# A transformer block in fp32: values before projection on TensorE, with the copies and products around them reordered

### What does this kernel compute?

```python
# x: (16, 1024, 256); 16 heads of 16, windows of 64 tokens; w_gate, w_up, w_down: int8 range, hidden 768
def attn(x, w_attn, w_proj):
    q, k, v = split(einsum('btc,ec->bte', x, w_attn))          # per window and head
    att = softmax(einsum('bnihd,bnjhd->bnhij', q, k) / 4, -1)
    y = einsum('bnhij,bnjhd->bnihd', att, v)
    return einsum('btc,oc->bto', y, w_proj)
def ffn(x, w_gate, w_up, w_down):                              # weights times 1/127
    h = silu(x @ wg.T) * (x @ wu.T)
    return h @ wd.T
x = x + layernorm(attn(layernorm(x), w_attn, w_proj))
x = x + layernorm(ffn(layernorm(x), w_gate, w_up, w_down))
```

### What does the change do?

In each step, three orders change. TensorE makes group b's values before group c's projection (the values' wait for the end of up's third product moves with them). ScalarE copies the values out before it normalises x of group a, where the copy stood after the first exponentials. VectorE takes group e's third product with up before the low part of yT. Nothing else changes, and no work is added or left out.

```diff
@@ -478,6 +478,13 @@
                         pe.wait_ge(softmax_steps, count(c, 8, 6))
                     scores(0, 0)
                     scores(0, 1)
+                if b.live:
+                    if e.live:
+                        pe.wait_ge(glu_steps, count(e, 2 * HP, 6))
+                    elif c.live:
+                        pe.wait_ge(k_even_out, count(b, 1, 1))
+                        pe.wait_ge(k_odd_out, count(b, 1, 1))
+                    values()
                 if c.live:
                     pe.wait_ge(yT_lo_done, count(c, 1, 1))
                     if e.live:
@@ -486,12 +493,6 @@
                 if at_flag(s):
                     sum_low_sizes()
                 if b.live:
-                    if e.live:
-                        pe.wait_ge(glu_steps, count(e, 2 * HP, 6))
-                    elif c.live:
-                        pe.wait_ge(k_even_out, count(b, 1, 1))
-                        pe.wait_ge(k_odd_out, count(b, 1, 1))
-                    values()
                     pe.wait_ge(softmax_steps, count(b, 8, 2))
                     scores(1, 0)
                     scores(1, 1)
@@ -624,6 +625,8 @@
                     copy(yT_hi[:, :, :], yT_ps[:, :, :], yT_hi_done)
                 if e.live:
                     h_high(e, 2)
+                if b.live:
+                    values_out(b)
                 if a.live:
 
                     normalise("in", a, xn, x_sb[a.parity])
@@ -634,7 +637,6 @@
                     copy(attn_sb[:, :, :], split(turn0[:, :]), attn_out)
                 if b.live:
                     exponentials(b, 0)
-                    values_out(b)
                 if a.live:
                     act.wait_ge(xT_done, count(a, 1, 1))
                     copy(xT_hi[:, :, :], split(turn1[:, :]), xT_hi_done)
@@ -776,11 +778,11 @@
 
             def step(s):
                 f, a, b, c, e = s.shift(2), s.shift(1), s, s.shift(-1), s.shift(-2)
+                if e.live:
+                    times_up(e, 2, turn1[:, :])
                 if c.live:
                     dve.wait_ge(yT_hi_done, count(c, 1, 1))
                     low(yT_lo[:, :, :], yT_ps[:, :, :], yT_hi[:, :, :], yT_lo_done)
-                if e.live:
-                    times_up(e, 2, turn1[:, :])
                 if at_flag(s):
                     set_flag()
                 if b.live:
```

### Where does the old version spend its time?

One profiled execution on the slowest core, in us unless ns is written; L12 is line 12 of the kernel. 1 busy time (PEld: TensorE's weight loads), 2 busy tenths in 40 slices (PEclk: granted clock), 3 DMA queues, 4 the chain that ended last, 5 costly groups with the idle time before them and its releaser, 6 DMA issues.

```text
span 1507.2 us, 46511 instructions
## 1 busy us (share of the span) xinstructions
PE 1340.2 (89%) x17462; PEld 1238.9 (82%) x17462; DVE 1321.6 (88%) x2835; ACT 940.4 (62%) x1621; POOL 820.4 (54%) x905
## 2 busy tenths in 40 slices
PE   5799999999999999999999999999999999999984
PEld 4688888888888888888888888888888888888884
DVE  4588999999999999999999999999999999999883
ACT  5466666666666666666666666666666666666652
POOL 0255565555555556556556556556556556555553
PEclk8799999999999999999999999999999999999997
DMA  3111111111111111111111111011011111111110
GB/s 119 44 44 31 56 56 35 49 56 38 46 56 42 42 56 44 40 56 47 37 56 49 35 56 56 28 56 56 28 56 56 33 50 56 36 47 56 36 30 22
DMA packets 67443, 71.03 MB, mean 47 GB/s; under 512 B 7248, under 2 KB 58960, under 8 KB 67408
## 3 DMA queue, kind: packets, MB, share of 16 engines
q1 hardware_dynamic: 67408, 70.55, 15.4%
HBM read 20.19 MB, written 16.78 MB: 25 GB/s over the span
## 4 chain that ended last, share of the span: by engine, by line
PE 43%; DVE 22%; ACT 18%; issue 13%; POOL 1%; DVEq 1%; DMA 1%; ACTq 0%; SPq 0%; POOLq 0%
PE turn L377 21%; PE score_ps L377 9%; DVE probs L742 5%; PE turn L360 5%; DVE score_max L736 5%; PE pT_ps L418 5%; DVE h_sb L767 4%; ACT ffn_sb L581 4%; ACT probs L592 4%; PE yT_ps L431 3%; DVE prob_sum L749 3%; ACT hT_hi L576 3%; ACT yT_hi L576 2%; ACT v_stage L576 2%; ACT pT L576 2%
## 5 line engine op out<-in xcount | busy, mean ns | idle before, releaser
L298 POOL TENSOR_TENSOR probs<-probs,inv_sum 128x512 f32<-128x512 f32 x256 | 294.3, 1169 | 415.5 <-DVE inv_sum L754 415.5
L304 POOL TENSOR_TENSOR hT_lo<-h_sb,hT_hi 128x512 fp32r<-128x512 f32 x192 | 247.9, 1291 | 74.5 <-ACT hT_hi L576 74.4
L377 PE MATMUL turn<-wd_hi,hT_hi 128*128 128x256 f32 x768 | 188.9, 288 | 5.9 <-POOL hT_lo L304 5.9
L576 ACT ACTIVATE pT<-pT_ps 128x512 f32<-128x512 f32 x256 | 152.1, 594 | 56.5 <-PE pT_ps L418 56.5
L377 PE MATMUL turn<-wd_hi,hT_lo 128*128 128x256 f32 x768 | 183.3, 281 | 0.0
L749 DVE TENSOR_REDUCE prob_sum<-probs 128x16 f32<-128x1024 f32 x128 | 156.2, 1220 | 21.1 <-ACT probs L592 21.1
L576 ACT ACTIVATE hT_hi<-h_sb 128x512 fp32r<-128x512 f32 x192 | 120.7, 629 | 85.6 <-DVE h_sb L767 85.4
L418 PE MATMUL pT_ps<-ident,probs 128*128 128x128 f32 x1024 | 156.3, 275 | 7.5 <-POOL probs L298 6.0
L736 DVE TENSOR_REDUCE score_max<-score_ps 128x16 f32<-128x1024 f32 x128 | 155.3, 1213 | 4.3 <-PE score_ps L404 4.3
L742 DVE TENSOR_TENSOR probs<-score_ps,score_max 128x1024 f32<-128x1024 f32 x128 | 156.0, 1219 | 2.2
L377 PE MATMUL turn<-xT_hi,wa_hi 128*128 128x256 f32 x512 | 154.9, 303 | 2.1 <-DVE xT_lo L704 1.4
(11 more groups left out here) (144 smaller groups left out, 4289.5 us busy)
## 6 DMA issues: line engine op xcount, KB each, us to landing
x_sb<-in_L_attn_x_dram SPq DMA_DIRECT2D x64, 256.0 KB, 2.8
x_res<-x_sb SPq DMA_DIRECT2D x64, 256.0 KB, 2.3
v_sb<-v_stage SPq DMA_DIRECT2D x256, 64.0 KB, 2.0
out_dram<-out_sb SPq DMA_DIRECT2D x64, 256.0 KB, 2.2
wa_raw<-in_L_attn_w_attn_dram SPq DMA_DIRECT2D x1, 768.0 KB, 4.9
wg_int<-in_L_ffn_w_gate_dram SPq DMA_DIRECT2D x1, 768.0 KB, 7.4
wu_int<-in_L_ffn_w_up_dram SPq DMA_DIRECT2D x1, 768.0 KB, 9.2
wd_int<-in_L_ffn_w_down_dram SPq DMA_DIRECT2D x1, 768.0 KB, 10.5
```

What stands on the lines that cost most here:

```text
L298: pool.tensor_tensor(p[:, m], p[:, m], inv[:, m].unsqueeze(3).broadcast_to([P, 4, 2, WIN]), ALU.mult).then_inc(probs_scaled, 1)
L304: pool.tensor_tensor(hT_lo[:, j, :, :], h_sb[:, j, :].rearrange("p (b t) -> p b t", b=2), hT_hi[:, j, :, :].bitcast(f32), ALU.subtract).th ...
L377: mm = pe.matmul(out_ap, x, y, start=(i == 0 and k == 0), stop=(i == n - 1 and k == len(products) - 1))
L576: act.activation(to, of, ACT.Copy, scale=scale).then_inc(done, 1)
```

### How fast was the old version?

| | |
|---|---|
| time, median of 3 | 1509.38 us (1507.63 to 1512.68) |
| span of the profiled execution | 1507.2 us |
| PE busy | 1340.2 us (89%) |
| PE weight load busy | 1238.9 us (82%) |
| DVE busy | 1321.6 us (88%) |
| ACT busy | 940.4 us (62%) |
| POOL busy | 820.4 us (54%) |
| chain that ended last | PE 43%, DVE 22%, ACT 18%, issue 13% |

### Faster or slower?

Slower: a run takes 2.6% more time than it did.

The changed kernel takes 1550.51 us (median of 4, 1548.97 to 1551.53) against 1510.3 us for the kernel before beside it: ratio 1.0263, 95% interval 1.0246 to 1.028. It is slower by 40.2 us.

A forecast was written before the change was run, and what follows sets the result against it. VectorE's queue was taken to bound the step: the path to the attention statistics grows from 4.66 to 5.25 us, about 0.6 us a step, times 63 groups 38 us, giving 1547 us, 8 times in 10 between 1525 and 1563.

The forecast's parts named there:

- VectorE's queue bounds the step: Between successive third gate products VectorE is busy almost without a gap; TensorE and ScalarE have slack there.
- The lost wait before yT_lo (the low part of the attention result) is worth 0.3 us: VectorE's 0.38 us wait before yT_lo goes; the maximum of the scores can start about 0.3 us sooner.
- The path from the third gate product to the attention statistics grows from 4.66 to 5.25 us: With the projection behind the values, gate, up, hand-over, values, projection and copy take 5.10 us; 5.25 taken, against 4.66.
- ScalarE's order makes a second path of nearly the same length: On ScalarE, after the values' products at 3.01 us: values' copy 0.58, xn 1.08, attn_sb 0.58, together 5.25 us.
- Everything behind the statistics moves with them; 63 groups pay 0.6 us: VectorE's second maximum, x2n, x2T_lo and gate products move too; 63 x 0.6 = 38 us slower, 1547 us.
- TensorE's earlier transposes could carry forward: Rival: statistics don't set the period, xn's transposes come about 1 us sooner; 19 us less, 1490 us; faster 0.12.

### Why was the prediction right?

The forecast was 1547 us (1525 to 1563), slower with a chance of 0.82; measured were 1550.5 us, against 1510.3 before.

The main cause: VectorE, whose queue sets the length of a step, waits 0.88 us a step for the copied projection (attn_sb), for which it did not wait before. The projection now stands behind the values' products on TensorE, and these start only when up's third product has left their bank. With VectorE's new order alone the kernel took 1501.5 us; with TensorE's new order added it took 1545.4 us on the same chip: 43.9 us for the order that puts the projection behind the values. Where TensorE kept the new order and all its products but reported the projection 8 products sooner (their results left out, ScalarE's order as before), the wait vanished and the kernel took 1493.8 us, 0.988 of the kernel before.

Point by point:

- *"VectorE's queue bounds the step."* Right, as far as added and removed waits can show it. Before, VectorE was busy in 20.53 of a step's 22.43 us. The step grew by 0.65 us while no engine's busy time grew by more than 0.2 us, and VectorE's new and lost waits account for 0.57 of it. With VectorE's new order alone, where attn_sb was in time, leaving out 8 of the projection's 12 products gave 7.6 us; had TensorE's queue bound the step, 8 x 0.117 us (the distance of two products in the trace) x 64 = 60 us were due. With TensorE's new order and ScalarE's old one, reporting the projection 8 products early brought the kernel from 1.021 to 0.988 of before, TensorE's work unchanged. The changed kernel's chain of the work that ended last pointed elsewhere, to GpSimd with 39% and VectorE with 2%, but GpSimd stood 6.2 us a step waiting for VectorE's sums.
- *"The lost wait before yT_lo (the low part of the attention result) is worth 0.3 us."* Right in kind, too large in size. Alone it gave 12.4 us by the medians (7 to 13 by the interval), and 0.13 us a step in the steps read (22.43 to 22.30), not 19 us. Two things took the rest: in every second step, where the kernel's loop of two steps turns, a gap of 0.24 us between the gate product and up's product comes to light that the wait had covered (0.12 us a step), and attn_sb then arrives only just in time, with a gap of 0.08 us a step before the statistics.
- *"The path from the third gate product to the attention statistics grows from 4.66 to 5.25 us."* Right: 5.22 us, and 5.48 in the steps with the loop's gap. The terms held: the values' first product came 0.06 us after up's product ended (0.14 taken), the values took 1.47 us, the projection's last product ended 1.53 us after its first began (1.51 taken for each).
- *"ScalarE's order makes a second path of nearly the same length."* Right. In the step read the projection ended on TensorE at 706.69 us, and ScalarE came to copy it at 706.84. Putting ScalarE's order back alone left the kernel at 1.021 of before, against 1.026 for the whole change. Reporting the projection early with ScalarE's new order left it at 1.025. Only both together removed the wait.
- *"Everything behind the statistics moves with them; 63 groups pay 0.6 us."* Right: 0.65 us in the steps read, 64 x 0.65 = 42 us against 40.2 measured. The forecast 38 us lacked two terms that partly cancel, the loop's gap (0.12 us a step more) and the wait for x2T_lo, the low part of the second normalised x (0.07 us less); that the total came so close is in part luck.
- *"TensorE's earlier transposes could carry forward" (the way to a faster end).* The transposes of xn did come 1.4 us sooner (5.07 us after the third gate product instead of 6.46), but TensorE then waited 1.6 us a step for GpSimd's scaled probabilities, which hang on VectorE's sums. This is the largest new wait of TensorE, and it is an effect: with ScalarE's old order TensorE waits just as long for the values' copy and no longer for GpSimd, and the kernel is only about half a per cent faster.

The Trainium skill, in "Perfetto Trace Analysis", section "Optimization Strategy", says to look for the gaps on the engine that one optimises for and then for what ends them. The traces agree for VectorE: its gap before the attention statistics (0.83 us in the step read) and its releaser, the copy of the projection, named the cause, while TensorE's longer gap did not.

What stays open: the exact share of ScalarE's order when the projection is late. It is 0.5% by the two ratios, from two comparisons, and about 0.04 us a step (3 us) by the lengths of the steps. No run made VectorE's own work shorter; that its queue sets the step rests on the waits that were added and removed. The gap of 0.24 us belongs to the loop's turn by its place: it stands in the first step of the turns read, and not in the steps written out before and behind the loop (after the change, up's product follows without it at 80.32 and at 1419.09 us); what in the turn takes the time is not shown.

### What carries over to other kernels?

When two pieces of work on a fast engine change places, ask which of their results the binding engine's queue takes first; that one goes first, even if the other has its bank free and feeds the next engine sooner. A copy that the binding engine waits for has two ends, the product and the place in the copying engine's queue: shortening one shows little while the other is as long. A wait that is removed is worth less than its length where it covered something else, here a gap at the loop's turn and a result that was only just in time, and the longest new wait in a list, or the engine that the profile's chain names first, may only follow from a shorter wait elsewhere: take the wait away in a run before blaming it.

### What did the runs show of the hardware that was not expected?

With TensorE's and VectorE's new order, ScalarE's old one and a projection of 4 products in place of 12, TensorE stood still for 0.84 and, 0.70 us later, for 0.97 us. 18 of 63 steps were about 1.5 us longer (23.65 and 23.89 us against 22.15 and 22.37); all 18 have a mean granted clock of 0.93, and in the two read in detail it fell behind the gaps to 0.50, the lower of its two levels (1.2 GHz), for some 4 us. 18 x 1.5 = 27 us, so that the shorter projection gave back 19.5 us instead of the 48 expected (1525.9 us, 1.008 of the kernel before). Where the 8 products stayed, their results unused, the clock was 1.00 in every step but the last and the kernel took 1493.8 us, 0.988 of the kernel before. The old order of TensorE and ScalarE with the short projection kept 1.00 too, in all steps but the last two (1493.8 us).

The Trainium skill, in "TensorE: Matmul & The Clock Gate", section "A second HAM failure mode: psum-queue depth-cycling", tells of a bf16 kernel whose short idle times between groups of matmuls make the clock swing between its two levels. The run with the short projection agrees, with 0.50 behind gaps under 1 us; that like gaps (0.83 and 0.97 us) leave the clock at 1.00 in other steps is seen in the run and not explained by it.
